# Half 0's int8 block moved into the last pass of a two-layer tower kernel, and its final tail rearranged

## The edit

Half 0's int8 block moves. Its tokens are centred by ScalarE at the start of pass 3, their factors found by VectorE ahead of the second softmax's end, their rounding done by GpSimd, and the transposes of the right-hand side, the transposes of the int8 tokens, the product and its scaling stand within pass 3. All int8 products go to the ring that ScalarE empties; the row scale is applied by ScalarE, the column scale and the add by GpSimd (`finish`), except for the last two tiles, which VectorE takes. The difference h minus mean is no longer multiplied by rstd over the whole row: the largest magnitude is taken of the difference, and `factor` holds 127 rstd over it. For half 1, statistics and differences are read from PSUM, and h enters the output product as a float32 matmul with the identity; ScalarE copies the sum back to h. The statistics use `bn_aggr` everywhere. `attend` of unit 2 moves ahead of the first output products, and the last unit's two pairs have banks of their own, so that ScalarE rounds one pair while TensorE works on the other, and VectorE takes the difference from PSUM. The last two tiles are stored one by one. The diff is cut to its core; the old int8 code on VectorE (lines 968 to 1006 of the kernel before) goes, and VectorE's `quantise_tokens` keeps its last three steps.

```diff
+                pool.wait_ge(factor_ready, 1)
+                for i in range(HT):
+                    pool.tensor_scalar(xn[:, i, :], xn[:, i, :], factor[:, i:i + 1], MAGIC, ALU.mult, ALU.add)\
                         .then_inc(rounding, 1)
+                for i in range(0, HT, 2):
+                    x = xn[:, i:i + 2, :]
+                    pool.wait_ge(rounding, HT + i // 2)
+                    pool.tensor_scalar(x, x, MAGIC + INT8_MAX, MAGIC - INT8_MAX, ALU.min, ALU.max)\
+                        .then_inc(rounding, 1)
+                for i in range(0, HT, 2):
+                    pool.wait_ge(rounding, HT + i // 2 + 1)
+                    pool.tensor_scalar(xq[:, i:i + 2, :], xn[:, i:i + 2, :], MAGIC, None, ALU.subtract)\
+                        .then_inc(xq_ready, 1)
+            def finish(i):
+                for e in range(2):
+                    if e == 0:
+                        pool.wait_ge(y_rows, i // 2 + 1)
+                    else:
+                        pool.wait_ge(act_emptied, A["product", i // HT, i % HT // 2] + 1)
+                    pool.tensor_tensor(y[:, i + e, :], y[:, i + e, :], rsb[:, :], ALU.mult).then_inc(y_columns, 1)
+                for e in range(2):
+                    pool.wait_ge(y_columns, i + e + 1)
+                    if i >= HT:
+                        pool.wait_ge(h_kept, i - HT + e + 1)
+                    pool.tensor_tensor(y[:, i + e, :], y[:, i + e, :], h[:, i + e, :], ALU.add).then_inc(y_ready, 1)
...
                 split_o(1)
+                if p == PASSES - 1:
+                    quantise_tokens()
                 split_o(2)
                 split_o(3)
                 if p < PASSES - 1:
                     split_all(p)
+                else:
+                    pool.wait_ge(act_emptied, A["scale", KD - 1] + 1)
+                    finish(0)
+                    finish(2)
                 split_o(4)
                 split_o(5)
-                split_o(6)
-                split_o(7)
+                if p < PASSES - 1:
+                    split_o(6)
+                    split_o(7)
...
             power(7, 1, 0, 2)
-            quantise_tokens()
-            for i in range(0, TILES - 2, 2):
-                pool.wait_ge(dve_emptied, D_AT["product", i // HT, i % HT // 2] + 1)
-                for e in range(2):
-                    pool.tensor_tensor(y[:, i + e, :], scaled[:, i + e, :], h[:, i + e, :], ALU.add)\
-                        .then_inc(y_ready, 1)
+            power(8, 1, 2, HT)
+            finish(HT)
...
                 pe.wait_ge(pt_ready, p * UNITS + unit + 1)
-                out = [a_use((p, "o", 2 * unit + c)) for c in range(2)]
+                apart = p == PASSES - 1 and unit == UNITS - 1
+                if not apart:
+                    out = [a_use((p, "o", 2 * unit + c)) for c in range(2)]
                 for j in range(2):
                     pair = 2 * unit + j
+                    if apart:
+                        out = [a_use((p, "o", pair)), a_use((p, "o", pair, "b"))]
...
                                                pt[rows, unit % 2, (e * 2 + j) * HT + i, :], start=True, stop=True)
-                mm.then_inc(act_full, 2)
+                    if apart:
+                        mm.then_inc(act_full, 2)
+                if not apart:
+                    mm.then_inc(act_full, 2)
...
                     out = slots[i // 2][:, i % 2, 0:D]
+                    if pairs[0] == 0 and p == PASSES - 1:
+                        pe.wait_ge(h_biased, PASSES)
+                        pe.matmul(out, ident[:, :], h[:, HT + i, :], start=True, stop=False)
                     cols = slice(i * P, (i + 1) * P)
                     for k in pairs:
-                        pe.matmul(out, ot_hi[:, k, cols], wo_hi[layer][k], start=(k == 0), stop=False)
+                        pe.matmul(out, ot_hi[:, k, cols], wo_hi[layer][k],
+                                  start=(k == 0 and p < PASSES - 1), stop=False)
                         pe.matmul(out, ot_hi[:, k, cols], wo_lo[layer][:, k, :], start=False, stop=False)
             def out_lo(p, pairs, tiles=range(HT)):
                 layer = p // HALVES
-                pe.wait_ge(o_lo, p * PAIRS + pairs[-1] + 1)
+                if p == PASSES - 1 and pairs[-1] == PAIRS - 1:
+                    pe.wait_ge(o_last, 4)
+                else:
+                    pe.wait_ge(o_lo, p * PAIRS + pairs[-1] + 1)
...
+            def int8_product(half, s):
+                bank = a_use(("product", half, s))
+                pe.wait_ge(act_emptied, A["int8", half, 2 * s + 1] + 1)
+                for e in range(2):
+                    i = 2 * s + e
+                    for k in range(KD):
+                        mm = pe.matmul(bank[:, e * D:(e + 1) * D], xqT[:, half, k, i * P:(i + 1) * P], rq[:, k, :],
+                                       start=(k == 0), stop=(k == KD - 1))
+                mm.then_inc(act_full, 1)
...
                 project_v(p, 6)
+                if p == PASSES - 1:
+                    turn_rhs()
+                    turn_quantised()
                 attend(p, 1)
                 scores(p, 3)
                 project_v(p, 7)
                 if p < PASSES - 1:
                     turn(p, normalised)
+                else:
+                    int8_product(0, 0)
+                    int8_product(0, 1)
+                    attend(p, 2)
                 for tiles in ((0, 1), (2, 3)):
                     out_hi(p, range(4), tiles)
                     out_lo(p, range(4), tiles)
-                attend(p, 2)
-                fill()
                 if p < PASSES - 1:
+                    attend(p, 2)
+                    fill()
...
             attention(2, 6, lambda: project_qk(3, 0), lambda: project_qk(3, 1))
-            attention(3, None, turn_rhs, turn_quantised)
-            int8_product(0)
-            for i in range(HT):
-                if i == 0:
-                    pe.wait_ge(rounding, 4)
-                elif i == 2:
-                    pe.wait_ge(xq_ready, 2)
-                int8_transpose(1, i)
-            int8_product(1)
+            attention(3, None, None, None)
+            for s in range(D_OUT):
+                pe.wait_ge(xq_ready, D_OUT + s + 1)
+                int8_transpose(1, 2 * s)
+                int8_transpose(1, 2 * s + 1)
+                int8_product(1, s)
...
+            def round_o(pair):
+                p = PASSES - 1
+                filled((p, "o", pair))
+                filled((p, "o", pair, "b"))
+                first = A[p, "o", pair] % A_RING
+                assert first + 1 < A_RING
+                src = banks[:, first:first + 2, (pair % 2) * HT * HP:(pair % 2 + 1) * HT * HP]\
+                    .rearrange("p c (i k) -> p i c k", k=HP)
+                act.activation(ot_hi[:, pair, :].rearrange("p (i c k) -> p i c k", c=2, k=HP), src, ACT.Identity,
+                               bias=bqkv[1][:, 2 * PAIRS + pair:2 * PAIRS + pair + 1]).then_inc(act_emptied, 2)
...
+            def centre(k, half, first, last):
+                act.wait_ge(mean_ready, k + 1)
+                for i in range(first, last):
+                    at = half * HT + i
+                    src = h[:, at, :] if half == 0 else out_bank(i)
+                    act.activation(xn[:, i, :], src, ACT.Identity, bias=moments[:, at, 0:1], scale=-1.0)\
+                        .then_inc(centred, 1)
+            def out_bank(i):
+                return dslot[D_AT[PASSES - 1, "out", i // 2] % D_RING][:, i % 2, 0:D]
+            def keep_h(s):
+                act.wait_ge(dve_full, D_AT[PASSES - 1, "out", s] + 1)
+                for i in (2 * s, 2 * s + 1):
+                    act.activation(h[:, HT + i, :], out_bank(i), ACT.Copy).then_inc(h_kept, 1)
+            def empty_product(half, s):
+                act.wait_ge(factor_ready, half + 1)
+                bank = filled(("product", half, s))
+                for e in range(2):
+                    i = half * HT + 2 * s + e
+                    ins = act.activation(y[:, i, :], bank[:, e * D:(e + 1) * D], ACT.Identity,
+                                         scale=tscale[:, i:i + 1])
+                    if e == 0:
+                        ins.then_inc(y_rows, 1)
+                ins.then_inc(act_emptied, 1)
             def attention(p, fill, fill_more):
                 empty_v(p, 0)
                 empty_v(p, 1)
+                if p == PASSES - 1:
+                    centre(6, 0, 0, HT)
...
                 empty_v(p, 6)
+                if p == PASSES - 1:
+                    empty_rhs()
+                    empty_int8(0)
                 empty_o(p, 1)
                 empty_v(p, 7)
                 if p < PASSES - 1:
                     empty_turn(p)
-                exp(p, 3)
-                empty_o(p, 2)
-                fill()
-                empty_o(p, 3)
-                fill_more()
+                    exp(p, 3)
+                    empty_o(p, 2)
+                    fill()
```

(140 more changed lines are left out.)

53 lines of the change are left out of this document (21 added, 32 removed).

## The program it belongs to

```python
h = tok(x)                              # patch embedding + bias + positions
h = h + attn0(layernorm(h))             # 16 heads of 64, causal within the 16 tokens of an image
h = h + ffn_fp8(layernorm(h))           # relu, hidden size 1024
h = h + attn1(layernorm(h))             # the same with alibi
h = h + int8_product(layernorm(h), rhs) # below

lhs_scale = max(|lhs|, per token) / 127;  rhs_scale = max(|rhs|, per column) / 127
q_lhs = clip(round(lhs / lhs_scale), -127, 127);  q_rhs likewise
out = (q_lhs @ q_rhs) * lhs_scale * rhs_scale
```

## Baseline

| | |
|---|---|
| median of 3 runs | 315.37 us (315.07 to 316.15) |
| profiled execution, its own time | 315.15 us |
| profiled execution, span of the trace | 313.4 us |
| TensorE busy | 288.8 us, 92% of the span |
| VectorE busy | 229.0 us, 73% |
| ScalarE busy | 156.8 us, 50% |
| GpSimd busy | 90.3 us, 29% |
| chain that ended last | TensorE 58%, VectorE 26%, ScalarE 4% |

### Profiler output for the unedited kernel

One profiled execution on the slowest core, in us unless ns is written; L12 is line 12 of the kernel. 1 busy time (PEld: TensorE's weight loads), 2 busy tenths in 40 slices (PEclk: granted clock), 3 DMA queues, 4 the chain that ended last, 5 costly groups with the idle time before them and its releaser, 6 DMA issues.

```text
span 313.4 us, 7807 instructions
## 1 busy us (share of the span) xinstructions
PE 288.8 (92%) x3364; PEld 239.6 (76%) x3364; DVE 229.0 (73%) x456; ACT 156.8 (50%) x270; POOL 90.3 (29%) x99
## 2 busy tenths in 40 slices
PE   8999999998999999999998999999999999988522
PEld 7778778888888788979886777788988778777401
DVE  0069699998449978952687998697807669789495
ACT  1037784773724376563868334568462446724300
POOL 3010510324515020633340450034353103303463
PEclk9999999999999999999999999999999999997955
DMA  6999400000000000400930000000000000000003
GB/s 189 291 391 411 150 3 2 2 3 0 4 0 2 2 2 3 135 4 0 311 127 0 1 2 3 0 2 2 2 2 2 2 0 2 2 3 2 0 0 134
DMA packets 9265, 17.19 MB, mean 55 GB/s; under 512 B 1424, under 2 KB 6928, under 8 KB 8720
## 3 DMA queue, kind: packets, MB, share of 16 engines
q1 hardware_dynamic: 9232, 16.71, 15.2%
HBM read 15.66 MB, written 1.05 MB: 53 GB/s over the span
## 4 chain that ended last, share of the span: by engine, by line
PE 58%; DVE 26%; ACT 4%; DMA 3%; issue 3%; SPq 3%; POOL 1%; DVEq 0%; ACTq 0%
PE banks L475 38%; DVE pt L1157 6%; DVE work L1123 5%; PE banks L533 4%; PE dslot L515 4%; PE dslot L553 4%; PE dslot L554 3%; DMA work<-wqkv_dram 3%; PE dslot L562 3%; SPq L315 3%; DVE work L1147 2%; DVE wqkv L1013 2%; DVE rowsum L1142 1%; POOL xt L356 1%; DVE work L1131 1%
## 5 line engine op out<-in xcount | busy, mean ns | idle before, releaser
L475 PE MATMUL banks<-xt,wqkv 128*128 128x512 f32 x384 | 93.2, 396 | 0.7 <-POOL xt L356 0.6
L475 PEld LDWEIGHTS banks<-xt,wqkv 128*128 128x128 f32 x384 | 71.5, 188 | 18.5 <-POOL xt L356 0.9
L475 PE MATMUL banks<-wqkv,xt 128*128 128x512 f32 x192 | 51.5, 404 | 0.0
L1157 DVE STREAM_TRANSPOSE pt<-work 32x512 f32<-32x512 f32 x64 | 45.0, 703 | 1.2
L385 POOL TENSOR_TENSOR ot_lo<-ot_full,ot_hi 128x512 fp32r<-128x512 f32 x16 | 20.3, 1287 | 74.1 <-ACT ot_hi L801 74.1
L475 PEld LDWEIGHTS banks<-wqkv,xt 128*128 128x128 f32 x192 | 34.8, 188 | 8.1
L385 POOL TENSOR_TENSOR ot_lo<-early,ot_hi 128x512 fp32r<-128x512 f32 x16 | 20.2, 1286 | 65.8 <-ACT ot_hi L801 65.8
L554 PE MATMUL dslot<-wo_lo,ot_hi 128*128 128x256 f32 x128 | 31.9, 285 | 0.0
L784 ACT ACTIVATE work<-banks 128x512 f32<-128x512 f32 x24 | 14.2, 597 | 29.0 <-PE banks L475 26.5
L1183 DVE TENSOR_TENSOR h<-dslot,h 128x256 f32<-128x256 f32 x16 | 6.0, 415 | 29.7 <-PE dslot L562 29.7
L348 POOL TENSOR_TENSOR rstd<-veps,mhalf 128x4 f32<-128x4 f32 (+1 forms) x9 | 9.5, 1056 | 53.5 <-DVE veps L954 53.5
(11 more groups left out here) (118 smaller groups left out, 511.1 us busy)
## 6 DMA issues: line engine op xcount, KB each, us to landing
work<-wqkv_dram SPq DMA_DIRECT2D x6, 512.0 KB, 10.3
early<-wqkv_dram SPq DMA_DIRECT2D x6, 512.0 KB, 5.7
ot<-w_dram SPq DMA_DIRECT2D x2, 1024.0 KB, 13.4
early<-patches_dram SPq DMA_DIRECT2D x2, 768.0 KB, 8.6
wo<-wo_dram SPq DMA_DIRECT2D x1, 1024.0 KB, 13.5
early<-wo_dram SPq DMA_DIRECT2D x1, 1024.0 KB, 9.2
out_dram<-ot SPq DMA_DIRECT2D x4, 256.0 KB, 2.2
early<-tok_w_dram SPq DMA_DIRECT2D x6, 128.0 KB, 2.8
```

The costliest lines, as they stand in the source:

```text
L475: mm = pe.matmul(out, lhsT(a, k), rhs(b, k), start=((k, a, b) == terms[0]), stop=((k, a, b) == terms[-1]))
L1157: last = dve.transpose(pt[rows, q % 2, :, near], S[rows, q % 2, :, :])
```

## Expected

No single engine was taken as the bound: TensorE paces up to pass 3's last attend, then a serial tail, mostly VectorE. Savings of 6.2 us less 0.8 us charged give 5.4 us: 315.4 to 310.0 us, range 307.2 to 313.0 us.

## Measured

New time over old: 0.9747, so faster.

| | before | changed |
|---|---|---|
| median | 315.76 us (4 runs) | 307.76 us (306.96 to 308.41, 4 runs) |
| ratio to before | | 0.9747, 95% interval 0.9713 to 0.9781 |
| profiled execution, own time | 315.15 us | 308.41 us |
| profiled execution, span | 313.4 us | 306.3 us |
| mean granted TensorE clock | 0.971 | 0.983 |

A forecast was written before the change was run, and what follows sets the result against it.

The forecast's parts named there:

- The last unit's evictions: Between last attend and last output products: one activation instead of four follows the last matmul, some 1.8 us less.
- VectorE's part of the tail: Tail after the last attend: VectorE no longer adds the residual, normalises four tiles or scales half 0, about 3.5 us less.
- Half of the last scaling moved to ScalarE: In the tail, half of the last 1.74 us of scaling goes to ScalarE, saving 0.9 us.
- TensorE's added work in the pass: Pass 3: residual matmuls 2.2 us, half 0's product perhaps 1.7 us, and eviction waits, partly in idle time; charged 0.8 us.
- The hope that a busier TensorE keeps its clock: Pass 3: the clock that fell to 0.50 may hold, so 3.0 us of work would take half as long.
- The way to be slower: Pass 3: GpSimd rounds half 0 late, delaying the last attend about 8 us, giving 317 us; chance of slower 0.08.

## Review

### Why the prediction came out as it did

The main cause of the 8.0 us is that the serial tail behind the last attend became shorter. Of the 7.1 us between the two traces 6.7 us lie there: 1.9 us from the last attend to the first output product, 3.9 us from there to the last rounding, where VectorE was rid of adds, of the normalising, of half 0's scaling and of a wait for GpSimd, and 0.95 us in the last add and store. Pass 3 stayed as long as it was, 0.4 us shorter to the last attend's end, though TensorE was given more work in it, and it did so only because attend 2 moved ahead of the output products: with that move undone the kernel took 311.43 us instead of 307.76 us.

Point by point:

- **The last unit's evictions, 1.8 us forecast, as one copy by ScalarE instead of four was to stand between the last attend and the output product: right in size.** The stretch lost 1.89 us, and with the last unit's evictions as before it was 1.87 us longer and the kernel took 309.28 us. The path named was not complete: in that run it went through GpSimd's differences, 2.52 us for the two.
- **VectorE's part of the tail, 3.5 us forecast for adds, normalising and half 0's scaling taken off it: 3.86 us.** The named items left the chain: the adds (0.86 us), the normalising (1.7 us), half 0's scaling (0.88 us). The forecast left out other terms of like size, and its sum came out near because they nearly cancel. VectorE took over the first pair's rounding from GpSimd (0.63, 0.44 and 0.44 us, so 1.5 us more), and the small steps that make the scales and the factors took 0.6 us more. Against that it no longer waits 0.9 us for GpSimd's rstd, and the statistics, adds aside, are 1.1 us shorter on the chain, where TensorE's product of the last two tiles now stands in place of VectorE's statistics of the first two; the rounding of the second pair, which had begun beside GpSimd, is 0.2 us shorter. The 0.3 us still missing are gaps and overlaps between steps. Two runs bear on the size. With the residual back on VectorE the stretch from the last attend to the last rounding was 1.45 us longer, though the pass was 1.75 us shorter and the time stayed the same, 307.61 us. With half 0's transposes, product, scaling and adds put behind the output products it was 2.57 us longer, and the kernel took 309.91 us; GpSimd then worked beside VectorE's last steps, which took 5.57 us instead of 3.09 us. So half 0's block in the pass is worth about 2 us, and the residual on TensorE nothing. What the centring by ScalarE gives by itself was not tried.
- **Half of the last scaling moved to ScalarE, 0.9 us forecast: wrong, nothing.** From the last rounding to the end of the last scaling it took 3.29 us before and 3.30 us after. The first pair's scaling had run beside TensorE's product of the second pair, from 307.67 us on, so taking it from VectorE shortened nothing. The first pair's product left this stretch as well, 0.87 us; in its place the chain now waits 0.8 us, from 300.41 to 301.24 us, for ScalarE's copies of the last transposes, and the last product took 1.03 us, both kernels being at half clock there.
- **0.8 us charged for TensorE's added work in the pass: wrong in sign.** It was a gain of 0.8 us from attend 0 on, of which a start 0.4 us later left 0.4 us. The work was overpriced: 0.43 us a residual instead of 0.55 us, 0.89 us for the product instead of 1.7 us. The first price is from the mean duration of a matmul, which in a pipeline is longer than the distance between matmuls (275 ns, where the chain of the kernel before has four in 0.71 us); the second is what the product takes in the kernel before, at half clock. The hold by the evictions ahead of attend 1, some 2.2 us, was real, and the forecast gave it no size of its own. And moving attend 2 was not priced at all: the forecast let the added work fill TensorE's idle time, which it does only because the move puts the output products behind attend 2. Without the move the changed kernel needed 33.1 us from attend 0 to the last attend's end, with it 29.3 us, before the change 30.1 us. So the added work and waits did cost 3.0 us, and the move gave back 3.8 us, of which 2.6 us of idle time and 0.8 us for the last attend, at the clock that fell to 0.61, are the larger parts. The hope that a busier TensorE keeps its clock was right: it was 1.00 from 280 to 288 us.
- **Last add and store, not in the forecast: 0.95 us.** VectorE's last two adds took 1.22 us while GpSimd was adding and 0.76 us now, 0.46 us; one store for both tiles cost 0.27 us in its trace, and the times, 307.89 us against 307.76 us, do not settle its size. The remaining 0.2 us was not isolated.
- **The way to be slower**, GpSimd rounding half 0 so late that the last attend comes 8 us later, did not come about: its last step ended at 270.7 us, and what held attend 1 until 271.86 us was ScalarE's evictions, 2 us and not 8 us.

Together: -1.89 - 3.86 + 0.0 - 0.41 - 0.95 = -7.1 us, where the forecast had -1.8 - 3.5 - 0.9 + 0.8 = -5.4 us. That this is not further off is in part luck: the 0.9 us of scaling that gave nothing and the 0.95 us of the last add and store that was left out cancel, and the time of 307.76 us lies near the lower end of the forecast range, 307.2 us. The move of attend 2 is no gain of its own: on the kernel before it took the time to 316.31 us, ratio 1.0033 (1.0017 to 1.0048), since TensorE then waited 5.0 us for half 0's rounding on VectorE and went on at half clock.

### What to carry to other kernels

When work is added to a busy engine, price it by the distance between its instructions at the clock it will run at, and look for what the same change reorders: here one step issued earlier, so that ready matmuls cover the evictions behind it, gave back 3.8 us where all the work and waits added cost 3.0 us. In a serial tail, work off the chain can still lengthen it by slowing an engine that is on it, and an item that ran beside another engine's step gives nothing when it is removed. A move that leaves its engine waiting elsewhere can lose twice, by the wait and by the clock after it.

### What the runs showed of the hardware

VectorE's steps from and to SBUF took longer while GpSimd worked: two float32 multiply-and-adds of 128x256 took 1.51 us instead of 0.62 us and one minimum-and-maximum of 128x512 took 0.83 us instead of 0.43 us, while a maximum over 128x512 took 0.68 us either way. With attend 2 moved ahead on the kernel before, GpSimd's differences fell beside another of VectorE's steps, and the slow step changed with them: half 0's normalising took 1.38 us instead of 2.39 us, and the four multiply-and-adds behind it 2.99 us instead of 1.14 us. The Trainium skill, "GPSIMD Engine Reference", section 1 Specifications, says that GpSimd's SBUF interfaces are shared with VectorE, with contention for VectorE instructions in a 2-port perf mode or with two SBUF inputs. The trace agrees for two inputs, as the last adds took 1.22 us beside GpSimd and 0.76 us without; the mode of the other steps does not show in it.

TensorE's granted clock was 0.61 over 3 us behind an idle time of 2.6 us, and 0.50 behind one of 5.0 us, and the same 64 matmuls took 1.92 us instead of 1.09 us. The Trainium skill, "TensorE: Matmul & The Clock Gate", section "What's actually happening", gives two levels, 1.2 and 2.4 GHz, of which activity releases the higher. The stretches at 0.50 and 1.00 agree, and 0.61 reads as the mean of a stretch that holds both: the distance between its matmuls goes from 0.12 to 0.21 us at 288.7 us.
